# Two layer norms by halves of tokens, a second projection beside the first norm, and maxima one tile ahead

### What is the reference?

```python
x = x + _L0_xattn_ref(_layernorm(x), ctx_512, ...)   # 16 heads, wide rotary query of 768, latent context of 256
x = x + _L0_attn_ref(_layernorm(x), ...)             # short convolutions, gated delta rule, 16 heads of 128
x = x + _L0_ffn_ref(_layernorm(x), ...)              # 1024 -> 2048 -> 2048 -> 1024, ReLU

def _layernorm(x, axis=-1, eps=1e-05):
    m = jnp.mean(x, axis=axis, keepdims=True)
    v = jnp.var(x, axis=axis, keepdims=True)
    return (x - m) / jnp.sqrt(v + eps)
```

### Which lines change?

The last output chunk before the second and the third norm is computed in two halves of 512 tokens, and the steps of the norm and the GEMM behind it go half by half. The projections of heads 0 and 1 run together as the first norm's chunks come out. In the first attention batch the maximum of a score tile is taken one tile ahead, and the next batch's query parts are issued behind the scores of their tile.

```diff
-        def ln_act(e, z, between=None):
...
+            if late:
+                late()
...
+        def half_mm(e, s, dst, x, k, first, last):
+            wh, wl = whi[:, s, k * P:k * P + P], wlo[:, s, k * P:k * P + P]
+            for a, (w, half) in enumerate(((wh, x[0]), (wh, x[1]), (wl, x[0]))):
+                mm = e.matmul(dst, w, half, start=(first and a == 0), stop=(last and a == 2))
+            return mm
...
+        def last_stats(e, z, r):
+            for b, t in ((6, XT[:, KC - 1, :]), (7, lnX[1])):
+                if b == 7:
+                    e.wait_ge(sq_rdy, SQ0[z] + 8 + r)
+                elif r:
+                    e.wait_ge(acc_rd, acc_done(LN_OF[z], KC - 1))
+                else:
+                    e.wait_ge(lh_x, z)
+                for j in (2 * r, 2 * r + 1):
+                    mm = e.matmul(bank(b)[32 * j:32 * j + 32, 0:QT], xones[:, 0:32], t[:, j * QT:(j + 1) * QT],
+                                  start=False, stop=True)
+                mm.then_inc(ln_mm, 1)
...
+        def half_spread(e, b, t, r):
+            for j in range(2):
+                mm = e.matmul(bank(b)[:, j * RQ:(j + 1) * RQ], pick[:, (2 * r + j) * P:(2 * r + j + 1) * P], t,
+                              start=True, stop=True)
+            mm.then_inc(bc_mm, 1)
+        def spread_mean(e, z, r):
+            e.wait_ge(pk, 5 * z + 5)
+            e.wait_ge(ln_a, 8 * z - 4 + 4 * r + 2)
+            half_spread(e, 6 if r else 4, lnm, r)
+        def spread_inverse(e, z, r):
+            e.wait_ge(ln_v, 6 * z - 3 + 3 * r + 3)
+            if not r:
+                e.wait_ge(acc_rd, acc_done(LN_OF[z], KC - 2))
+            half_spread(e, 7 if r else 1, lnr, r)
...
+        def last_chunk_pe(e, name, z, sh, sl):
+            def operand(k, r):
+                if name == "do":
+                    return [t[:, k, :].rearrange("p (b t) -> p b t", t=T)[:, :, r * T // 2:(r + 1) * T // 2] for t in (sh, sl)]
+                return [token_half(t[:, k, :], r) for t in (sh, sl)]
+            m = KC - 1
+            e.wait_ge(acc_rd, m + ACC0[name] + 1)
+            for r in range(2):
+                for q in range(2):
+                    if r == 0:
+                        e.wait_ge(w_rdy, UNIT0[name] + 2 * m + q + 1)
+                    for k in range(8):
+                        mm = half_mm(e, q, bank(2 + r), operand(8 * q + k, r), k, q == 0 and k == 0, q == 1 and k == 7)
+                        if r == 1 and q == 1 and k == 3:
+                            spread_mean(e, z, 0)
+                    if r:
+                        mm.then_inc(w_used, 1)
+                    elif q:
+                        mm.then_inc(lh_mm, 1)
+                    if q == 0:
+                        if r:
+                            last_stats(e, z, 0)
+                        else:
+                            ln_stats(e, z, m - 1, 0)
+            spread_inverse(e, z, 0)
...
+        def half_act(e, z, squared, more):
+            def sums(r):
+                rows = slice(64 * r, 64 * r + 64)
+                e.wait_ge(pk, 5 * z + 1)
+                e.wait_ge(ln_mm, 4 * z - 2 + 2 * r + 1)
+                e.activation(lnm[rows], bank(6)[rows, 0:QT], ACT.Copy).then_inc(ln_a, 1)
+                e.activation(lnv[rows], bank(6)[rows, 0:QT], ACT.Square).then_inc(ln_a, 1)
+            def roots(r):
+                rows = slice(64 * r, 64 * r + 64)
+                e.wait_ge(ln_v, 6 * z - 3 + 3 * r + 2)
+                e.activation(lnd[rows], lnv[rows], ACT.Sqrt).then_inc(ln_a, 1)
+            def means(r):
+                e.wait_ge(bc_mm, 4 * z - 2 + 2 * r + 1)
+                e.activation(token_half(lnM, r), bank(6 if r else 4), ACT.Copy).then_inc(ln_a, 1)
+            def hi(r, c):
+                e.wait_ge(ln_x, 16 * z + 8 * r + c + 1)
+                e.activation(token_half(xnh[:, c, :], r), bank(4 + c % 2), ACT.Copy).then_inc(ln_h, 1)
+            sums(0)
+            roots(0)
+            means(0)
+            squared()
+            more()
+            hi(0, 0)
+            hi(0, 1)
+            sums(1)
+            hi(0, 2)
+            hi(0, 3)
+            roots(1)
+            hi(0, 4)
+            hi(0, 5)
+            means(1)
+            hi(0, 6)
+            hi(0, 7)
+            for c in range(KC):
+                hi(1, c)
...
+        def half_pool(e, z):
+            for r in range(2):
+                e.wait_ge(ln_a, 8 * z - 4 + 4 * r + 4)
+                for c in range(KC):
+                    if c > 3:
+                        e.wait_ge(ln_x, 16 * z + 8 * r + c - 3)
+                    e.tensor_tensor(token_half(lnT[:, c % 4, :], r), token_half(XT[:, c, :], r), token_half(lnM, r),
+                                    ALU.subtract).then_inc(ln_t, 1)
+        def half_dve(e, z, first_low, added, second_low):
+            def variance(r):
+                rows = slice(64 * r, 64 * r + 64)
+                e.wait_ge(ln_mm, 4 * z - 2 + 2 * r + 2)
+                e.wait_ge(ln_a, 8 * z - 4 + 4 * r + 2)
+                e.tensor_tensor(lnv[rows], bank(7)[rows, 0:QT], lnv[rows], ALU.subtract).then_inc(ln_v, 1)
+                e.wait_ge(ln_v, 6 * z - 3 + 3 * r + 1)
+                e.tensor_scalar(lnv[rows], lnv[rows], 0.0, LN_EPS, ALU.max, ALU.add).then_inc(ln_v, 1)
+            def inverse(r):
+                rows = slice(64 * r, 64 * r + 64)
+                e.wait_ge(ln_a, 8 * z - 4 + 4 * r + 3)
+                e.reciprocal(lnr[rows], lnd[rows]).then_inc(ln_v, 1)
+            def pair(r, c0):
+                for c in (c0, c0 + 1):
+                    e.wait_ge(ln_t, 16 * z - 8 + 8 * r + c + 1)
+                    if r or c > 1:
+                        e.wait_ge(ln_l, 16 * z + 8 * r + c - 1)
+                    e.tensor_tensor(bank(4 + c % 2), token_half(lnT[:, c % 4, :], r), bank(7 if r else 1),
+                                    ALU.mult).then_inc(ln_x, 1)
+                for c in (c0, c0 + 1):
+                    e.wait_ge(ln_h, 16 * z + 8 * r + c + 1)
+                    hi = token_half(xnh[:, c, :], r)
+                    e.tensor_tensor(token_half(xnl[:, c, :], r), bank(4 + c % 2), hi, ALU.subtract).then_inc(ln_l, 1)
+            first_low()
+            variance(0)
+            inverse(0)
+            added()
+            e.wait_ge(bc_mm, 4 * z - 2 + 2)
+            pair(0, 0)
+            second_low()
+            variance(1)
+            pair(0, 2)
+            inverse(1)
+            pair(0, 4)
+            pair(0, 6)
+            e.wait_ge(bc_mm, 4 * z - 2 + 4)
+            for c in range(0, KC, 2):
+                pair(1, c)
...
         def gemm_pe_ln(e, name, z):
-            e.wait_ge(acc_rd, ACC0[name] + 2)
+            before = LN_OF[z]
+            e.wait_ge(acc_rd, acc_done(before, KC - 2))
+            e.wait_ge(lh_x, z)
+            last_stats(e, z, 1)
             e.wait_ge(w_rdy, UNIT0[name] + 2)
-            for k in range(KC):
-                e.wait_ge(ln_l, ln_done(z, k))
-                for m in range(2):
-                    unit_mm(e, m, bank(2 * m, 2), xnh, xnl, 0, [k], k == 0, k == KC - 1, k == KC - 1)
+            for r in range(2):
+                if r:
+                    e.wait_ge(acc_rd, acc_done(before, KC - 1))
+                for k in range(KC):
+                    e.wait_ge(ln_l, 16 * z + 8 * r + k + 1)
+                    for u in range(2):
+                        mm = half_mm(e, u, bank(2 * u + r), [token_half(t[:, k, :], r) for t in (xnh, xnl)], k, k == 0, k == KC - 1)
+                        if r and k == KC - 1:
+                            mm.then_inc(w_used, 1)
+                    if not r and k == 1:
+                        spread_mean(e, z, 1)
+                    if not r and k == 5:
+                        spread_inverse(e, z, 1)
...
-            ln_dve(e, 0, lambda: split_lo(e, 0, 0))
-
-            split_lo(e, 1, 1)
+            def splits():
+                for u in range(2):
+                    split_lo(e, u, u)
+            ln_dve(e, 0, splits)
...
-            ln_act(e, 0, lambda: split_hi(e, 0, 0, 0, True))
-            split_hi(e, 1, 1, 0, True)
+            ln_act(e, 0, lambda: split_hi(e, 0, 0, 0, True), lambda: split_hi(e, 1, 1, 0, True))
...
-                    if not last:
+                    if not first and not last:
                         gemm(h + 1, 1 - hs, *KSL[p])
...
-            e.wait_ge(w_rdy, 1)
+            e.wait_ge(w_rdy, 2)
             for k in range(KC):
                 e.wait_ge(ln_l, ln_done(0, k))
-                unit_mm(e, 0, bank(0, 2), xnh, xnl, 0, [k], k == 0, k == KC - 1, k == KC - 1)
+                for h in range(2):
+                    unit_mm(e, h, bank(2 - 2 * h, 2), xnh, xnl, 0, [k], k == 0, k == KC - 1, k == KC - 1)
...
                 e.wait_ge(w_used, h + 1)
-                e.activation(qhl[hs][0], bank(0, 2), ACT.Copy, scale=1.0 / W_SCALE).then_inc(q_hi, 1)
```

(89 more changed lines are left out.)

### Where does the old version spend its time?

How to read it: one execution, slowest core, us unless ns; L and a number is a source line. 1 busy time by engine, 2 the same in 40 slices (tenths; PEclk the granted TensorE clock), 3 DMA queues, 4 the chain that set the end, 5 groups by cost and what they waited for, 6 DMA issues and landing times.

```text
span 2537.8 us, 39461 instructions
## 1 busy us (share of the span) xinstructions
PE 2432.5 (96%) x15153; PEld 1168.9 (46%) x15153; DVE 1528.3 (60%) x1897; ACT 1031.5 (41%) x1389; POOL 849.2 (33%) x465
## 2 busy tenths in 40 slices
PE   6999997799999989979999999999998999999999
PEld 2333332355555544435554445555443444444444
DVE  5666668777777721157766666776115446666654
ACT  4212222566666611144435455654114333443422
POOL 4777777576667400020008604553002000000000
PEclk9999999899999999989999999999999999999999
DMA  4111112555555441101113113665112212222721
GB/s 145 36 53 35 53 61 78 114 117 119 120 112 118 98 134 44 48 27 55 46 40 60 58 42 74 125 126 114 53 50 100 83 34 71 79 84 96 261 84 59
DMA packets 293644, 209.56 MB, mean 83 GB/s; under 512 B 241840, under 2 KB 260272, under 8 KB 293296
## 3 DMA queue, kind: packets, MB, share of 16 engines
q1 hardware_dynamic: 275568, 204.91, 29.5%
q0 software_dynamic: 1088, 2.16, 0.6%
q10 hardware_dynamic: 16896, 1.18, 0.4%
HBM read 139.92 MB, written 17.96 MB: 62 GB/s over the span
## 4 chain that ended last, share of the span: by engine, by line
PE 75%; POOL 8%; issue 7%; DVE 6%; ACT 3%; DMA 1%; SPq 0%; ACTq 0%; POOLq 0%; DVEq 0%
PE ps L177 38%; PE ps L1820 17%; PE ps L906 6%; PE ps L891 6%; POOL arena L688 5%; PE ps L1252 3%; PE ps L921 2%; PE ps L875 2%; DVE arena L642 1%; POOL wlo L163 1%; DVE arena L1241 1%; POOL arena L681 1%; PE ps L290 1%; PE ps L527 0%; DMA arena<-ctx 0%
## 5 line engine op out<-in xcount | busy, mean ns | idle before, releaser
L177 PE MATMUL ps<-arena,whi 128*128 128x512 f16 x3584 | 928.8, 382 | 30.7 <-DVE arena L365 18.4
L177 PEld LDWEIGHTS ps<-arena,whi 128*128 128x128 f16 x3584 | 343.1, 98 | 483.5 <-issue 66.4
L177 PE MATMUL ps<-arena,wlo 128*128 128x512 f16 x1792 | 535.8, 381 | 0.0
L1820 PE MATMUL ps<-arena,whi 128*128 128x512 f16 x1344 | 399.8, 379 | 0.0
L177 PEld LDWEIGHTS ps<-arena,wlo 128*128 128x128 f16 x1792 | 176.2, 98 | 214.2 <-issue 4.9
L642 DVE TENSOR_TENSOR arena<-ps,arena 128x1024 f32<-128x1024 f32 x192 | 221.3, 1215 | 86.9 <-PE ps L569 86.8
L688 POOL TENSOR_TENSOR arena<-arena 128x1024 f32<-128x1024 f32 x96 | 226.0, 2375 | 112.8 <-DVE arena L642 112.8
L1820 PE MATMUL ps<-arena,wlo 128*128 128x512 f16 x672 | 254.7, 379 | 0.0
L167 DVE SCALAR_TENSOR_TENSOR wlo<-wst,whi 128x1024 f16<-128x1024 f32 x64 | 80.1, 1251 | 211.1 <-ACT whi L136 211.1
L1820 PEld LDWEIGHTS ps<-arena,whi 128*128 128x128 f16 x1344 | 131.5, 98 | 158.6
L891 PE MATMUL ps<-arena 128*128 128x512 f16 x768 | 185.6, 386 | 2.6 <-DVE arena L793 2.6
(11 more groups left out here) (182 smaller groups left out, 3045.0 us busy)
## 6 DMA issues: line engine op xcount, KB each, us to landing
wst<-wstream SPq DMA_DIRECT2D x112, 512.0 KB, 3.3
arena<-wstream SPq DMA_DIRECT2D x48, 512.0 KB, 3.4
arena<-ctx SPq DMA_DIRECT2D x32, 512.0 KB, 4.0
t_s<-wst SPq DMA_DIRECT2D x56, 128.0 KB, 1.9
arena<-t_s SPq DMA_DIRECT2D x8, 896.0 KB, 8.7
arena<-abstream SPq DMA_DIRECT2D x16, 384.0 KB, 4.3
arena<-xT SPq DMA_DIRECT2D x8, 512.0 KB, 6.9
arena<-xT SPq DMA_DIRECT2D x1, 4096.0 KB, 12.6
```

Of the source, the lines that this page charges most:

```text
L177: mm = e.matmul(dst[:, c * HALF:(c + 1) * HALF], w, x[:, k0 + k, c * HALF:(c + 1) * HALF], start=(first and k == ks[0] and a == 0), stop=( ...
L1820: mm = e.matmul(bank(p), w[:, s, k * P:(k + 1) * P], forms[name][x][:, k, :], start=(k == 0 and a == 0), stop=(k == 7 and a == 2))
```

### How fast was the old version?

| what | before |
|---|---|
| median of 3 | 2535.71 us (2534.74 to 2539.49) |
| the profiled execution's own time | 2539.61 us |
| its span in the trace | 2537.8 us |
| TensorE matmuls busy | 2432.5 us (96%) |
| VectorE, ScalarE, GpSimd busy | 1528.3, 1031.5, 849.2 us |
| TensorE waits for the norm's split (L365), all three norms | 18.4 us, 9 times, longest 4.3 |
| TensorE waits for the query split of the next batch (L1075) | 9.4 us, once |

### Faster or slower?

The kernel needs nearly the same time, 0.47% less.

The changed kernel takes 2524.18 us (median of 5, 2522.93 to 2528.96) where the kernel before takes 2538.74 us beside it (2534.74 to 2541.13): a ratio of 0.9953, 95% interval 0.994 to 0.9967, which is 8 to 15 us less. The forecast was 2516 us, from a sum of parts of -19.5 us.

The account below looks back on a forecast made before the run. TensorE was taken to bound the kernel (2432.5 of 2537.8 us busy), so only idle time could be won: 2535.7 - 12.5 - 3 - 4 = 2516 us, range 2507 to 2527; faster 0.92, same 0.05, slower 0.03.

Parts of the forecast that it names:

- sum of parts of -19.5 us: Whole kernel: 12.5 us won at the two later norms, 3 at the first head, 4 in the first attention batch.
- The gap in front of the GEMM: Later norms' ends: serial chain of 14.9 us before the next GEMM shrinks to about 7 us by halves.
- What the halves give back: Later norms: VectorE's added steps and two spreads inside the GEMM return about 1.5 us, leaving 6 to 6.5 per norm.
- The first head: First norm: 10 us of matmuls move into gaps, but GpSimd's chain starts only about 3.5 us earlier; 3 us won.
- The attention's first batch: Before tile 4's scores: scores first and maxima ahead remove TensorE's 9.44 us query-split wait; 4 us won net.
- The strongest way to slower: Second residual's last chunk: strided reads double 96 matmuls, plus 20 us; 2537 us, 2542 with gain partly lost; slower 0.03.

### Why was the prediction right, and where it was not?

The main cause of the gain is the two later norms by halves of tokens. With that part alone the kernel took 2528.55 us against 2537.08 before; at equal mean clocks that is 7.4 us (6.1 to 8.7) of the 10.3 us (9.3 to 11.3) that the whole change gives. In the five traces with the halves the stretch over the second norm takes 218.1 to 220.5 us and that over the third 191.6 to 192.4, in the three without 221.4 to 224.8 and 194.4 to 197.4. The second head's projection beside the first norm, alone, gives 4.9 us (3.8 to 6.0). The new order in the first attention batch alone took 2539.65 us against 2538.18, and 1.0 us more at equal clocks (0 to 2.0): no gain. The parts add up to -11.3 us, a microsecond more than the whole. The medians of the whole, 14.6 and 11.7 us less in two comparisons, hold a difference in clocks besides; whether the change itself raises the clock is not shown.

**The gap in front of the GEMM: right.** The forecast was that the serial chain between the last output chunk and the next GEMM shrinks from 14.9 to about 7 us, since ScalarE and VectorE work in order and the GEMM waits for a weight split put behind the first pair of chunks. At the second norm the gap is 5.4 us, but the chunk in front of it ends 2.1 us later, because the sums and the spread moved into it; the GEMM starts 7.4 us earlier (1095.42 instead of 1102.79) where 7.9 were forecast. What TensorE waits for last is that split, 3.36 us in the changed kernel and in the kernel with the halves alone.

**What the halves give back: mis-sized.** The forecast took 1.5 us per norm for steps put between the chunks and for two more spreads, and a net gain of 6 to 6.5 per norm. The trace shows 4.4 and 4.1. The two spreads inside the GEMM cost 2.1 us of TensorE's own time (the GEMM is 25.4 us long instead of 23.2), and another 0.65 us goes because GEMM outputs by halves finish closer together, so the next weights can be split only 0.5 us before the GEMM's end where it was 1.1. That is 2.8 us. VectorE's extra steps were not the limit: its last low part is done at 1118.2 and TensorE works without a wait to 1120.8. The third norm was not taken apart in this way. So 12.5 us were forecast for both norms, and 8.5 came in the traces, 7.4 in the time.

**The first head: the mechanism right.** The forecast was that GpSimd's chain to the third head's weights can start only 3.5 us earlier, and 3 us would be left of the 10 us of matmuls moved. The chain starts 2.3 us earlier (first wide product at 49.85 instead of 52.17) and ends 2.3 us earlier. The third head's projection starts at 68.05 instead of 71.06, 3.0 us earlier, because TensorE now stands ready and waits for GpSimd's split itself (0.17 us), where before it came 0.85 us after it. The five traces with this part reach the first score matmul at 446.7 to 447.3 us, the three without at 450.1 to 451.6. In the time this part alone gives 4.9 us at equal clocks, 2 more than forecast. Its trace has 3 us more in the attention's first batch, where the load of the next context had landed earlier (42.2 us to batch 1 instead of 45.1); whether that comes from the part or from the execution, one trace doesn't tell.

**The attention's first batch: wrong.** The forecast was that TensorE's 9.4 us wait for the next batch's query split goes when scores are issued first and maxima taken ahead, and that 4 us of it are won. Reading the longest wait of the busiest engine as the price was the mistake. Batch 1 starts when VectorE has made the last value-weight split, a row of steps in VectorE's order that tile 4's scores did not hold up. In the kernel before those scores were done at 475.0; VectorE stood waiting until 475.13, but for ScalarE's part of a value-weight split, and ScalarE had waited for GpSimd's sum of the next context. Only behind that split did VectorE take tile 4's maximum (477.36). In the changed kernel the maximum came 8.7 us earlier (468.66), TensorE's wait was still 7.2 us, and batch 1 came no earlier. The change put a rotation of the first context behind tile 1's maximum, which waits 3.4 us for scores that TensorE makes only after two parts of the query start. The rotation came 6.6 to 7.5 us behind the first score matmul instead of 3.4, and batch 1 46.0 to 48.5 us behind it instead of 42.2 to 45.5. With the rotation moved in front of that maximum, and nothing else changed, the distance was 44.0 us. The granted TensorE clock at the head of the stretch differed between the executions, but the order stays when like is compared with like: at 0.51 to 0.54 of full speed in the first 6 us (nearly all at 1.2 of 2.4 GHz) the traces with the rotation early take 42.2 to 45.1 us and those with it late 48.5 twice, at 0.72 to 0.75 they take 44.0 and 45.5 against 46.0. So the place of the rotation costs in this stretch, between half a microsecond and several. In the two traces of 48.5 us, 2.1 us of it are a split on VectorE that took 3.3 us beside a GpSimd sum, where it took 1.2 in the changed kernel's other trace (last section).

**What stays open.** The total time bears out that nothing was gained there, not that 3 us were lost. At equal clocks the kernel with the attention put back stands at 2523.2 us, with only the rotation moved at 2523.7, as changed at 2523.9: within the bounds of 1 to 2 us. Each trace is one execution, and the stretch itself varied by 2.5 us between two executions of the changed kernel; whether the traces show more loss than the usual execution has, or part of it is made up later, the runs don't tell.

**The range.** 2524.18 us lies in the range of 2507 to 2527, and faster was right, but by 0.5% and not 0.8%. Against the sum of -19.5 us stand -10.3 at equal clocks: the halves gave 5 us less than forecast, the attention 5 less, the first head 2 more, and the whole is 1 short of the parts' sum. So the time lies in the range, 3 us from its upper end, because the range was wide enough for a gain of half the sum; that two misses of 5 us did not carry it out was luck. The strongest way to slower, matmuls that read half the tokens in short strided runs at half the speed, did not happen: the delta rule's 48 matmuls on the second half took 10.47 us, as many as 48 on contiguous tokens.

### What carries over to other kernels?

A chain between two GEMMs can be hidden in good part under half of the GEMM in front of it, but count what the halves put into that GEMM and the one behind: the extra matmuls on the bounding engine, and the consumer's buffers that come free later. Before an order is changed to remove a wait, find what releases the end of the stretch; here it was the last of a row of steps on VectorE, and a step that waited in front of them moved them by 1 to 4 us. When work is moved into a gap, see which engine's chain sets the next start: 10 us of matmuls moved gave 3 in the traces and 5 in the time.

### What did the runs show of the hardware?

The spans of one kernel's executions go with the mean granted TensorE clock: 32 executions of the kernel before have clocks of 0.981 to 0.989 of full speed, and the span falls by about 1.2 us for each 0.001. A difference of 5 us between two medians of few runs, on one core, can go with such a difference in clocks; the executions list the clock, so kernels can be compared at the same one.

VectorE and GpSimd held each other up where both worked from SBUF, the on-chip memory. The two traces of the changed kernel, which differ by 2.5 us in the first attention batch, show it. In the first, GpSimd's sum (L1280) starts 0.13 us ahead of VectorE's third split of value weights (L946), and the split takes 3.29 us:

```profile
480.17 2.34 POOL L1280 TENSOR_TENSOR arena<-arena 128x1024 f32<-128x1024 f32 x1
480.30 3.29 DVE L946 SCALAR_TENSOR_TENSOR arena<-arena 128x1024 f16<-128x1024 f32 x1 [0.83 <-ACT arena L942]
```

In the second the split starts 0.23 us ahead; it takes 1.23 us, and the sum takes 3.21 instead of 2.34:

```profile
479.37 1.23 DVE L946 SCALAR_TENSOR_TENSOR arena<-arena 128x1024 f16<-128x1024 f32 x1 [0.83 <-ACT arena L942]
479.60 3.21 POOL L1280 TENSOR_TENSOR arena<-arena 128x1024 f32<-128x1024 f32 x1
```

The second to start ends about as late as if it had begun when the first ended (480.17 + 2.34 + 1.2 = 483.7, measured 483.6). The Trainium skill, page "SBUF — State Buffer", section "SBUF: two separate sides", says that the two engines share a pair of ports under an exclusive lock, held for a whole instruction, when the VectorE operation has two SBUF inputs and the GpSimd operation reads SBUF; these two rows agree. Which of the two comes first was settled here by a few tenths of a microsecond. The 2.1 us that it cost VectorE are not the whole story of the 2.5 us: at the start of this split the second trace was already 1.3 us ahead, counted from the first score matmul, and 0.8 us were made up behind it. At the head of the stretch (447 to 451 us) the granted TensorE clock was 0.50 of full speed (1.2 GHz) in the first trace and 0.62 (part at 1.2, part at 2.4 GHz) in the second, both after a wait of 2.6 us, and the first score matmuls took 2.74 and 2.10 us.

The 512 KB load of the next context did not land at the same time in every execution: GpSimd waited for it until 464.87 in the kernel before (10 us after the issue), and did not wait for it at all in the execution with the second projection alone, where the product started 8 us after the issue.
